# A Flamingo block on eight cores: probabilities times values in three f16 terms in every group, ternary clips on GpSimd, loads in another order

## The chip, the cores and the metric

One Trainium2 chip, all 8 cores. Every core runs the same program on its own sequence of a batch of 8, with all the weights loaded by every core. The time is device microseconds of the slowest core. Lower is better.

## The reference

Two layers of cross attention with a feed-forward block behind each, added to `x` (112 x 512 per core) through gates (tanh of two numbers per layer). Cut to what matters:

```python
# attention, 16 heads; kv_r = rope(ctx) is 375 x 128
q_hk  = (x_norm @ Wq.T)                  # 112 x 16 x 128
q_big = einsum(q_hk, w_kc_q)             # 112 x 16 x 384; layer 0: rope on it
q_r   = einsum(q_big, W_qr)              # 64 per head
k_r   = einsum(kv_r, W_kr)
attn  = softmax(q_r @ k_r.T)             # 112 x 375 per head
ctx_c = einsum(attn, kv_r)               # "probabilities times values"
out   = einsum(ctx_c, w_kc_kv) @ Wo.T

# feed-forward of layer 0 (512 -> 2048 -> 512), for both matrices
scale = clip(mean(abs(w)), 1e-8)
wq    = clip(round(w / scale), -1, 1) * scale      # ternary weights
xq    = clip(round(layer_norm(x) * 127 / max(abs(x))), -128, 127) / ...
```

The feed-forward block of layer 1 is dense with a gelu between.

## The kernel before

The 16 heads go in four groups (`GROUPS`) of four heads per layer; `G` counts the groups of both layers, 0 to 7. `step(G)` is written out once for each engine and holds softmax and values of group `G` and, on the side, the queries of group `G+1`. The order on each engine is by hand: a step's places take `extra` work from lists in the calls of `step` (`more(0)` to `more(5)` on VectorE, to `more(4)` on ScalarE). Semaphores tie the engines.

What a step of layer 0 does, by engine (lines of the profile):

- TensorE: scores of a head as three f16 products (L535), in between pieces of `qh` (L429, from `wq`), `qb` (L444, from `kcq`) and `out_` (L590, from `wo`); then `turn`, 12 transposes of the probabilities (L544); `pv`, probabilities times values; `qr_` of the next group (L473), `lat_` (L576), `qd_` (L520).
- VectorE: for each head the maximum (L1058), later reciprocal and product with the probabilities (L1063, L1065); `rope`, products of the queries with sine and cosine (L1072), two for each of three blocks `j`.
- ScalarE: the exponential (L796), and the copies out of PSUM: transposed probabilities (L832), `ctxT` (L900), `lat`, `qd`, `qhk`, `wt_sb`.
- GpSimd: the sums of the rope (L1319), and the powers of -1/2.

`pv` has two forms. For `G < SPLIT_PV` (3 before) it is three f32 products (L559), and ScalarE writes the transposed probabilities in f32. From there on values and probabilities are split in a high and a low f16 half: six products of the high probabilities (L563), three of the low ones (L567), and VectorE makes each low half by subtraction (`turned_low`, L1031). On VectorE `turned_low` stands between the second and the third block of the rope, and `qr_` on TensorE starts only when all three blocks are done.

`step(3)` also begins layer 1: `wt(4)`, `v_(4)`, `wt(5)` form products of weights (L487, L501), and `total(1)` (L602) spreads the sum of absolute weights over the partitions.

The ternary weights lie in 16 halves of 128 x 1024 (`ffn`). Each half passes three stages: absolute sum (ScalarE L842 or VectorE L1093), rounding by a multiply with an int32 result (`round_`, ScalarE L859), and the clip to -1..1 (`ternary`, VectorE L1117, int32 to bf16). Halves 0 to 7 (first matrix) need `inverse(0)`, the others `inverse(1)`; each inverse waits for all sums of its matrix. `out_` of group 3 ends in `add_attention` (L1174) on VectorE, then moments, the power on GpSimd (L1335), and the quantisation of the normalised `x` (L1224 to L1232), which the first ternary product (L725) waits for.

All loads are issued by SyncE in one written order, and each waits for its buffer. The list of the DMAs is one queue. `gates` (two numbers twice) is read with a broadcast to 128 partitions (L340). `b2` (the bias of the second matrix) goes to the buffer of the rope's table (L363), the two halves of `b1` to `ffn` (L367). GpSimd multiplies `b2` by the gate (L1332) before it takes the power.

Of the kernel before, what the change touches and what calls it, by code (L numbers as in the profile page):

```python
# [34 lines left out]
P = 128  # L35
# [13 lines left out]
ABS_ON_ACT = 12  # L49
# [11 lines left out]
SPLIT_PV = 3  # L61
# [5 lines left out]
def flamingo(nc, w, tab, out_d):  # L67
    with ExitStack() as ctx:
# [36 lines left out]
        gates = sb("gates", [P, 4], F32)  # L105
        half_neg = sb("half_neg", [P, 2], F32)
# [294 lines left out]
        def _(pe):  # L401
# [147 lines left out]
            def pv(G):  # L549
# [55 lines left out]
            def step(G):  # L605
# [30 lines left out]
                if last_of_0:  # L636
                    wt(GROUPS)
# [787 lines left out]
```

## Time and profile before

| what | us |
|---|---|
| runs | 229.68, 230.5, 219.25 (median 229.68) |
| the profiled execution | 218.88 |
| its span on the slowest core, core 4 | 217.1 |
| spans of the eight cores | 212.3 to 217.1 |
| busy on core 4: PE, DVE, ACT, POOL | 194.9, 124.2, 120.2, 15.7 |

The span is the time from the first to the last instruction of a core; 1.8 us lie around it. Busy shares are means over stages: layer 0's attention lasts to about 104 us, its feed-forward to 130, layer 1's attention to 199, and its feed-forward to the end.

### The profile page before, as it was taken

How to read it: one execution, taken by the hardware profiler on the slowest of the kernel's cores; microseconds unless marked ns; L12 is line 12 of the kernel's file. 1: busy time of each engine (PE TensorE's matmuls, PEld its weight loads, DVE VectorE, ACT ScalarE, POOL GpSimd, SP SyncE). 2: the span in 40 equal slices, each digit the busy share in tenths (PEclk: the TensorE clock that was granted, in tenths of full speed). 3: DMA queues.
4: the chain of work that ended last, by engine and by line, in shares of the span. 5: the costliest groups of instructions: out<-in, count | busy, mean ns of one | idle time of the engine just before them, and what ended most of it. 6: DMA issues, size and time to landing. Idle time of an engine off the chain costs nothing.

```text
span 217.1 us, 3777 instructions; the slowest of 8 cores (212.3 to 217.1 us)
## 1 busy us (share of the span) xinstructions
PE 194.9 (90%) x1518; PEld 156.7 (72%) x1518; DVE 124.2 (57%) x282; ACT 120.2 (55%) x239; POOL 15.7 (7%) x23
## 2 busy tenths in 40 slices
PE   8498999749999998599879788999999999998994
PEld 7397897738678773376647668986878876767983
DVE  1109383326324967845786855077987886926603
ACT  2010357963379558665946671258777597563810
POOL 1005004000400040001120100000000000000000
PEclk9759999996999999889979999999999999999999
DMA  4999999499999999939999979998602405010001
GB/s 96 247 339 320 326 347 317 153 336 336 318 352 342 325 343 352 363 95 246 282 340 279 328 257 326 319 326 349 242 0 62 183 0 196 8 34 0 3 3 42
DMA packets 10416, 49.54 MB, mean 228 GB/s; under 512 B 1552, under 2 KB 2160, under 8 KB 6432
## 3 DMA queue, kind: packets, MB, share of 16 engines
q1 hardware_dynamic: 10400, 49.31, 69.5%
q8 instruction: 12, 0.20, 0.3%
q14 instruction: 4, 0.03, 0.1%
HBM read 49.08 MB, written 0.23 MB: 227 GB/s over the span
## 4 chain that ended last, share of the span: by engine, by line
PE 35%; issue 31%; DMA 16%; DVE 9%; SPq 3%; ACT 3%; POOL 1%; POOLq 0%; DVEq 0%
DMA kcq<-in_kcq 13%; PE ps L590 5%; PE ps L429 4%; DMA wq<-in_wq 4%; PE ps L444 3%; PE ps L780 3%; PE ps L768 3%; PE ps L725 2%; PE ps L559 2%; PE ps L544 2%; PE ps L487 2%; SPq L340 2%; PE ps L473 2%; PE ps L576 1%; DVE stat L1252 1%
## 5 line engine op out<-in xcount | busy, mean ns | idle before, releaser
L429 PE MATMUL ps<-xnT,wq 128*128 128x112 f32 x256 | 34.6, 290 | 3.7 <-DMA wq<-in_wq 3.3
L429 PEld LDWEIGHTS ps<-xnT,wq 128*128 128x128 f32 x256 | 33.2, 205 | 5.0 <-DMA wq<-in_wq 3.9
L590 PE MATMUL ps<-wo,lat 128*112 128x384 f32 (+2 forms) x104 | 31.4, 434 | 0.2 <-ACT lat L803 0.2
L796 ACT ACTIVATE prob<-ps,mxn 112x375 f32<-112x375 f32 x32 | 18.2, 570 | 17.4 <-DVE mxn L1058 17.3
L1058 DVE TENSOR_REDUCE mxn<-ps 112x1 f32<-112x375 f32 x32 | 17.2, 546 | 17.0 <-PE ps L535 16.6
L535 PE MATMUL ps<-kvT,qd 128*112 128x375 f16 x96 | 20.8, 328 | 1.8 <-ACT prob L796 1.6
L590 PEld LDWEIGHTS ps<-wo,lat 128*112 128x112 f32 x104 | 15.9, 178 | 8.6 <-issue 2.4
L675 PE MATMUL ps<-ones 128*128 128x128 f32 x144 | 19.8, 297 | 1.0 <-POOL half_neg L1323 1.0
L1031 DVE SCALAR_TENSOR_TENSOR ffn<-ffn 128x512 f16<-128x512 f32 x32 | 20.2, 685 | 0.4
L675 PEld LDWEIGHTS ps<-ones 128*128 128x128 f32 x144 | 18.8, 211 | 1.3 <-POOL half_neg L1323 1.0
L1072 DVE TENSOR_TENSOR roped<-ps,ropeq 128x448 f32<-128x448 f32 (+1 forms) x30 | 13.7, 523 | 9.0 <-PE ps L457 8.8
L859 ACT ACTIVATE ffn<-ffn,stat 128x1024 int32<-128x1024 f32 x16 | 17.7, 1140 | 0.0
L832 ACT ACTIVATE probT<-ps 125x448 f16<-125x448 f32 (+1 forms) x24 | 11.3, 541 | 10.1 <-PE ps L544 10.1
L535 PEld LDWEIGHTS ps<-kvT,qd 128*112 128x112 f16 x96 | 11.1, 131 | 7.7 <-ACT prob L796 4.7
L1031 DVE SCALAR_TENSOR_TENSOR qd<-ps,qd 128x448 f16<-128x448 f32 x8 | 5.0, 624 | 20.1 <-ACT qd L817 20.1
L868 ACT ACTIVATE ffn<-ffn 128x1024 f16<-128x1024 f32 x16 | 16.0, 1049 | 0.0
L1319 POOL TENSOR_TENSOR roped<-roped 128x448 f32<-128x448 f32 (+1 forms) x10 | 9.9, 1013 | 62.9 <-DVE roped L1072 62.9
L1065 DVE TENSOR_SCALAR prob<-prob,rinv 112x375 f32<-112x375 f32 x32 | 13.3, 416 | 1.1
L444 PE MATMUL ps<-qhk,kcq 128*128 128x112 f32 x72 | 10.6, 309 | 3.3 <-DMA kcq<-in_kcq 3.1
L444 PEld LDWEIGHTS ps<-qhk,kcq 128*128 128x128 f32 x72 | 10.1, 221 | 4.2 <-DMA kcq<-in_kcq 3.4
L544 PEld LDWEIGHTS ps<-ident,prob 112*125 112x125 f32 x96 | 11.4, 191 | 1.9 <-DVE prob L1065 1.0
L842 ACT ACTIVATE ffn<-ffn 128x1024 bf16<-128x1024 f32 x12 | 12.5, 1046 | 0.0
(135 smaller groups left out, 277.0 us busy)
## 6 DMA issues: line engine op xcount, KB each, us to landing
ffn<-in_ffn SPq DMA_DIRECT2D x16, 1024.0 KB, 16.4
wo<-in_wo SPq DMA_DIRECT2D x8, 1024.0 KB, 13.0
wq<-in_wq SPq DMA_DIRECT2D x7, 1024.0 KB, 10.5
kcq<-in_kcq SPq DMA_DIRECT2D x8, 768.0 KB, 15.0
qrkr<-in_qrkr SPq DMA_DIRECT2D x4, 640.0 KB, 22.1
kckv<-in_kckv SPq DMA_DIRECT2D x8, 256.0 KB, 13.7
qrkr<-in_qrkr SPq DMA_DIRECT2D x4, 512.0 KB, 8.0
wq<-in_wq SPq DMA_DIRECT2D x4, 256.0 KB, 8.1
```

Source lines behind the costliest of these rows:

```text
L429: last = nc.tensor.matmul(ps[:, qh_bank(G, h), h * S:(h + 1) * S], wq[:, G % 2, h, c], xnT[:, c], start=(c == 0), stop=(c == DK - 1))
L444: last = nc.tensor.matmul(ps[:, QBB + j, h * S:(h + 1) * S], kcq[:, G % 2, at:at + P], qhk[:, h], start=True, stop=True)
L535: last = nc.tensor.matmul(ps[0:S, SC[h % 2], 0:L], qd16[:, i, at:at + S], kvT16[:, k], start=(t == 0), stop=(t == 2))
L544: last = nc.tensor.transpose(ps[0:LP, TRB[c], h * S:(h + 1) * S], prob[0:S, h, c * LP:(c + 1) * LP], ident[0:S, 0:S])
L590: last = nc.tensor.matmul(ps[0:S, bank, cols], lat[:, G % 2, h], wo[:, G % 2, h, cols], start=(first and h == 0), stop=(final and h == HG ...
L675: nc.tensor.matmul(ps[:, bank, 0:P], ones[:, :], ones[:, :], start=True, stop=True)
L796: nc.scalar.activation(prob[0:S, h, :], ps[0:S, SC[h % 2], 0:L], ACT.Exp, bias=mxn[0:S, h:h + 1], accum_out=rsum[0:S, h:h + 1]).then_inc(e ...
L859: nc.scalar.activation(whole(n)[:, half], raw(n)[:, half], ACT.Copy, scale=winv[:, g:g + 1]).then_inc(rounded, 1)
L868: nc.scalar.activation(ffn16[:, n, 0, half], raw(n)[:, half], ACT.Copy, scale=W_SCALE).then_inc(f1_high, 1)
L1031: return nc.vector.scalar_tensor_tensor(dst, src, scale, high, ALU.mult, ALU.subtract)
L1058: nc.vector.tensor_reduce(mxn[0:S, h:h + 1], ps[0:S, SC[h % 2], 0:L], AX_X, ALU.max, negate=True).then_inc(max_done, 1)
L1072: last = nc.vector.tensor_tensor(roped[:, dst, cols].rearrange("p (h s) -> p h s", h=count), ps[:, QBB + j if bank is None else bank, cols ...
```

## The change

- `SPLIT_PV` is 0: `pv` takes the f16 form in all groups, and `turned_low` runs in groups 0 to 2 too (nine more on VectorE). The split of the values moves to step 0.
- Absolute sums: ScalarE keeps 5 (halves 0, 2, 4, 6, 14), VectorE makes 11 instead of 4.
- Rounding: halves 0 to 11 on ScalarE, 12 to 15 on VectorE. All 16 clips are on GpSimd, between its other work.
- The gates come as one row, are spread by a product with ones and pass through tanh at the start.
- SyncE's order: `wq(2)` two megabytes and `kcq(2)` one megabyte of feed-forward weights earlier, the last of those later, `wq(4)` behind `kcq(6)` and `qrkr(6)`, and `b2` behind `b1`.
- Step 3: `wt(4)` stands before the last scores, `out_(2)` and `v_(4)` before `turn`, `total(1)` behind it.

The diff, cut to its core:

```diff
-SPLIT_PV = 3
+SPLIT_PV = 0
@@ block.sync
             load_qrkr(0)
+            for n, g in (("g_xattn", 0), ("g_ffn", 2)):
+                sp.dma_start(gates_row[:, g:g + 2], w[n]).then_inc(gates_in, 16)
...
-            load_ffn(0, 0, 3)
+            load_ffn(0, 0, 1)
             load_wq(2)
-            load_ffn(0, 3, 4)
-            for n, g in (("g_xattn", 0), ("g_ffn", 2)):
-                sp.dma_start(gates[:, g:g + 2], w[n].to_broadcast([P, 2])).then_inc(gates_in, 16)
+            load_ffn(0, 1, 3)
             load_kcq(2)
             load_wo(0)
+            load_ffn(0, 3, 4)
...
+            load_kcq(6)
+            load_qrkr(6)
             load_wq(4)
-            load_kcq(6)
-            sp.wait_ge(rope_mul, QK * GROUPS)
-            sp.dma_start(b2[0:S], w["b2"].to_broadcast([S, D])).then_inc(b2_in, 16)
-            load_qrkr(6)
             sp.wait_ge(terned, 2 * 2)
             for i in range(2):
                 sp.dma_start(b1[i][0:S], w["b1"][:, i * F // 2:(i + 1) * F // 2]
                              .to_broadcast([S, F // 2])).then_inc(b1_in, 16)
+            sp.wait_ge(rope_mul, QK * GROUPS)
+            sp.dma_start(b2[0:S], w["b2"].to_broadcast([S, D])).then_inc(b2_in, 16)
@@ block.tensor, step
+                if last_of_0:
+                    wt(GROUPS)
                 scores(G, 3)
-                if last_of_0:
-                    total(1)
...
                 if last_of_0:
-                    wt(GROUPS)
+                    out_(G - 1, (2,))
+                    v_(GROUPS)
                 turn(G)
+                if last_of_0:
+                    total(1)
@@ block.scalar, step (the lists of the steps are changed too)
-                more(3)
                 if last_of_0:
                     take_v(GROUPS)
+                more(3)
...
+                if last_of_0:
+                    more(5)
@@ block.vector
-            step(0, [[], [], [], [], [(qd_low, 1)], []])
-            step(1, [[], [], [(sum_abs, 0)], [(inverse, 0)], [(qd_low, 2)], []])
-            step(2, [[(ternary, 0)], [(kv_low, False)], [(ternary, 1)], [(ternary, 2)],
-                     [(absolute, 12), (absolute, 13), (qd_low, 3), (ternary, 3), (absolute, 14),
-                      (ternary, 4)], []])
+            step(0, [[], [(kv_low, False)], [], [], [(absolute, 1), (qd_low, 1)], []])
+            step(1, [[(absolute, 3)], [(absolute, 5)], [], [],
+                     [(absolute, 7), (sum_abs, 0), (qd_low, 2), (inverse, 0), (absolute, 8)], []])
+            step(2, [[(absolute, 9)], [], [], [],
+                     [(absolute, 10), (absolute, 11), (qd_low, 3), (absolute, 12), (absolute, 13)], []])
-            step(3, [[(absolute, 15)], [(sum_abs, 1)], [(inverse, 1)], [(ternary, 5)],
-                     [(ternary, 6), (ternary, 7), (ternary, 8), (ternary, 9), (add_first, 0),
-                      (ternary, 10)], []])
+            step(3, [[], [], [(absolute, 15), (sum_abs, 1)], [(inverse, 1)],
+                     [(round_, 12), (round_, 13), (round_, 14), (round_, 15), (add_first, 0)], []])
@@ block.gpsimd
+            rope_sums(1)
+            rope_sums(2)
+            clip(0, 3)
+            rope_sums(3)
+            clip(3, 8)
             pool.wait_ge(b2_in, 16)
             pool.wait_ge(gates_done, 1)
             nc.gpsimd.tensor_scalar(b2[0:S], b2[0:S], gates[0:S, 2:3], 1.0, ALU.mult,
                                     ALU.mult).then_inc(b2_gated, 1)
+            clip(8, 11)
             pool.wait_ge(f0_var, 1)
             nc.gpsimd.tensor_tensor(DD, VE, half_neg[0:S, 0:1], ALU.pow).then_inc(f0_pow, 1)
 
+            clip(11, 13)
```

Three places in the order of the instructions. First VectorE between the softmax of group 0 and the start of group 1, before:

```order
L1063 RECIPROCAL rinv<-rsum 112x1
L1065 TENSOR_SCALAR prob<-prob,rinv 112x375
L1072 TENSOR_TENSOR roped<-ps,ropeq 128x448 x6
L1031 SCALAR_TENSOR_TENSOR qd<-ps,qd 128x448
L1058 TENSOR_REDUCE mxn<-ps 112x1 x2
```

and now:

```order
L1036 SCALAR_TENSOR_TENSOR kvn<-kvn 125x384
L1068 RECIPROCAL rinv<-rsum 112x1
L1070 TENSOR_SCALAR prob<-prob,rinv 112x375
L1077 TENSOR_TENSOR roped<-ps,ropeq 128x448 x4
L1036 SCALAR_TENSOR_TENSOR probT<-ps,probT 125x448 x3
L1077 TENSOR_TENSOR roped<-ps,ropeq 128x448 x2
L1098 TENSOR_REDUCE stat<-ffn 128x1
L1036 SCALAR_TENSOR_TENSOR qd<-ps,qd 128x448
L1063 TENSOR_REDUCE mxn<-ps 112x1 x2
```

The three low halves stand before the last two products of the rope, and an absolute sum behind them. Second, GpSimd from the rope's sums (`roped`) to the power for layer 0's feed-forward (`stat`), before:

```order
L1319 TENSOR_TENSOR roped<-roped 128x448 x6
L1332 TENSOR_SCALAR ropeq<-ropeq,gates 112x512
L1335 TENSOR_TENSOR stat<-stat,half_neg 112x1
L1339 TENSOR_TENSOR x<-x,ropeq 112x512
L1341 TENSOR_TENSOR stat<-stat,half_neg 112x2
```

and now (`ropeq` holds `b2` here):

```order
L1317 TENSOR_TENSOR roped<-roped 128x448 x4
L1335 TENSOR_SCALAR ffn<-ffn 128x1024 x3
L1317 TENSOR_TENSOR roped<-roped 128x448 x2
L1335 TENSOR_SCALAR ffn<-ffn 128x1024 x5
L1345 TENSOR_SCALAR ropeq<-ropeq,gates 112x512
L1335 TENSOR_SCALAR ffn<-ffn 128x1024 x3
L1349 TENSOR_TENSOR stat<-stat,half_neg 112x1
L1335 TENSOR_SCALAR ffn<-ffn 128x1024 x2
L1354 TENSOR_TENSOR x<-x,ropeq 112x512
L1335 TENSOR_SCALAR ffn<-ffn 128x1024 x3
L1357 TENSOR_TENSOR stat<-stat,half_neg 112x2
```

Three clips stand between the product with `b2` and the power, and two right behind the power. Third, SyncE's queue from `wo(3)` on, before:

```order
L315 DMA wo<-in_wo 128x2048
L288 DMA wq<-in_wq 128x2048
L296 DMA kcq<-in_kcq 128x1536
L363 DMA ropeq<-in_b 112x512
L304 DMA qrkr<-in_qrkr 128x1024
L367 DMA ffn<-in_b 112x1024 x2
```

and now:

```order
L317 DMA wo<-in_wo 128x2048
L298 DMA kcq<-in_kcq 128x1536
L306 DMA qrkr<-in_qrkr 128x1024
L290 DMA wq<-in_wq 128x2048
L369 DMA ffn<-in_b 112x1024 x2
L372 DMA ropeq<-in_b 112x512
```

`b2` (the DMA into `ropeq`) has moved from the third place to the last.

## Rows read from the trace of the kernel before

**Rows 1.** Spans and mean granted clock of two of the eight cores
```profile
core 4: 217.1 us, clock 0.960
core 6: 213.0 us, clock 0.968
```

**Rows 2.** Timeline of core 4, TensorE: start, us, engine, line; idle before in brackets
```profile
39.88 1.15 PE L429 MATMUL ps<-xnT,wq 128*128 128x112 f32 x8 [1.13 <-DMA wq<-in_wq]
...
48.20 1.15 PE L444 MATMUL ps<-qhk,kcq 128*128 128x112 f32 x8 [3.09 <-DMA kcq<-in_kcq]
...
49.69 3.54 PE L444 MATMUL ps<-qhk,kcq 128*128 128x112 f32 x16
...
70.63 1.93 PE L444 MATMUL ps<-qhk,kcq 128*128 128x112 f32 x16
```

**Rows 3.** Windows of core 4: busy by engine, then PEclk, DMA share, GB/s
```profile
41.00:42.00 1.00, 1.00 (x11) 0.95 (x8) 0.46 (x1) 1.00 (x3) 0.00 (x0) 1.00 0.19 62
...
50.00:51.00 1.00, 1.00 (x7) 1.00 (x7) 0.96 (x3) 0.48 (x2) 0.00 (x0) 0.50 0.98 336
```

**Rows 4.** The chain that ended last (start, us, what)
```profile
20.57 27.59 DMA kcq<-in_kcq
```

**Rows 5.** The page's DMA issues: KB, us to landing
```profile
gates<-in_g_ffn SPq DMA_DIRECT2D x1, 1.0 KB, 27.5
```

**Rows 6.** Timeline of core 4, end of step 0
```profile
31.18 3.27 DVE L1072 TENSOR_TENSOR roped<-ps,ropeq 128x448 f32<-128x448 f32 x6
...
32.91 2.45 PE L559 MATMUL ps<-probT,kvn 125*128 125x448 f32 x6
...
35.29 1.47 PE L473 MATMUL ps<-roped,qrkr 128*64 128x112 f32 x26
```

**Rows 7.** Timeline of core 4, step 3: the f16 form of pv
```profile
95.08 1.69 DVE L1031 SCALAR_TENSOR_TENSOR probT<-ps,probT 125x448 f16<-125x448 f32 x3 [3.71 <-ACT probT L832]
...
95.92 1.31 PE L563 MATMUL ps<-probT,kvn 125*128 125x448 f16 x6
...
97.07 0.73 PE L567 MATMUL ps<-probT,kvn 125*128 125x448 f16 x3
```

**Rows 8.** Groups by line and form: busy us, mean ns of one
```profile
L1117 DVE TENSOR_SCALAR ffn<-ffn 128x1024 bf16<-128x1024 int32 x16 | 11.1, 720 | 0.8 <-ACT ffn L859 0.8
...
L1093 DVE TENSOR_REDUCE stat<-ffn 128x1 f32<-128x1024 f32 x4 | 4.8, 1212 | 0.0
```

**Rows 9.** Timeline of core 4, step 3 to the end of its output
```profile
90.44 0.48 PE L602 MATMUL ps<-stat,ones 128*128 128x1 f32 x2 [1.62 <-DVE stat L1100]
90.85 2.83 PE L487 MATMUL ps<-kcq,qrkr 128*64 128x128 f32 x24
...
93.60 1.74 PE L544 MATMUL ps<-ident,prob 112*125 112x112 f32 x12
...
101.22 0.54 ACT L803 ACTIVATE lat<-ps 128x448 f32<-128x448 f32 x1 [2.30 <-PE ps L576]
...
104.83 0.62 DVE L1174 SCALAR_TENSOR_TENSOR x<-ps,gates,x 112x384 f32<-112x384 f32 x1 [0.96 <-PE ps L590]
```

**Rows 10.** Timeline of core 4, GpSimd and VectorE around layer 0's feed-forward
```profile
101.34 0.69 POOL L1332 TENSOR_SCALAR ropeq<-ropeq,gates 112x512 f32<-112x512 f32 x1 [23.02 <-DMA ropeq<-in_b]
...
107.27 0.72 POOL L1335 TENSOR_TENSOR stat<-stat,half_neg 112x1 f32<-112x1 f32 x1 [5.24 <-DVE stat L1222]
...
108.92 0.48 DVE L1231 TENSOR_SCALAR roped<-roped,stat 112x512 f32<-112x512 f32 x1
...
109.44 0.43 DVE L1232 TENSOR_SCALAR xn<-roped 112x512 bf16<-112x512 f32 x1
```

**Rows 11.** Windows of core 4 where the DMA queue runs dry, and while b2 loads
```profile
93.00:94.00 1.00, 1.00 (x10) 0.67 (x7) 0.00 (x0) 0.28 (x1) 0.00 (x0) 0.50 0.08 33
...
99.00:100.00 1.00, 1.00 (x8) 0.48 (x5) 0.78 (x2) 0.00 (x0) 0.00 (x0) 1.00 0.75 37
```

**Rows 12.** Two lines, GpSimd's rope sums and a VectorE product: ns min/median/max
```profile
L1319 POOL TENSOR_TENSOR roped<-roped x10: 658/1126/1514, 17.5 to 77.2; 128x448 f32<-128x448 f32 x6, 128x224 f32<-128x224 f32 x4
...
L1203 DVE TENSOR_TENSOR lat<-lat,v_sb x2: 346/576/805, 20.3 to 21.0; 125x192 f32<-125x192 f32 x2
```

More of the change, by code:

```diff
@@ L481, in wt @@
                 loaded(pe, qrkr_in, G)
+                if G == GROUPS + 1:
+                    pe.wait_ge(inv_made, 2)
                 for pair in range(HG // 2):
@@ L651, in step @@
                     qr_(n)
-                if last_of_0:
-                    out_(G - 1, (2,))
                 if ly == 0:
@@ L659, in step @@
                     qd_(n)
+                if G == 1:
+                    total(0)
                 if G == 0:
@@ L699, in _ @@
             keep_warm(WARM_ROPE, QHB)
+            pe.wait_ge(gates_in, 32)
+            nc.tensor.matmul(ps[:, QHB, 0:4], ones[0:1, :], gates_row[:, :], start=True,
+                             stop=True).then_inc(gates_spread, 1)
             qr_(0)
@@ L888, in step @@
                 exp(G, 3)
-                more(2)
                 if last_of_0:
                     take_wt(GROUPS)
+                more(2)
                 if queries and ly == 1:
@@ L932, in _ @@
                                  ACT.Copy).then_inc(qh_out, 1)
+            act.wait_ge(gates_spread, 1)
+            nc.scalar.activation(gates[:, :], ps[:, QHB, 0:4], ACT.Tanh).then_inc(gates_done, 1)
             take_qr(0)
@@ L1096, in sum_abs @@
             def sum_abs(g):
-                dve.wait_ge(absed, (2 * UP, ABS_ON_ACT)[g])
-                if g == 1:
-                    dve.wait_ge(absed_dve, 2 * CHUNKS - ABS_ON_ACT)
+                on_act = sum(i < 2 * UP * (g + 1) for i in ABS_ON_ACT)
+                dve.wait_ge(absed, on_act)
+                dve.wait_ge(absed_dve, 2 * UP * (g + 1) - on_act)
                 nc.vector.reduce_sum(asum2[:, g:g + 1], asum[:, 2 * g * UP:2 * (g + 1) * UP],
@@ L1111, in inverse, with round_ @@
                 dve.sem_inc(inv_made, 1)
-            def ternary(i):
-                n, half, _ = weights_of(i)
-                dve.wait_ge(rounded, i + 1)
-                nc.vector.tensor_scalar(tern(n)[:, half], whole(n)[:, half], 1.0, -1.0, ALU.min,
-                                        ALU.max).then_inc(terned, 1)
+            def round_(i):
+                n, half, g = weights_of(i)
+                nc.vector.tensor_scalar(whole(n)[:, half], raw(n)[:, half], winv[:, g:g + 1], None,
+                                        ALU.mult).then_inc(dve_rounded, 1)
             def w_low(i):
@@ L1327, in _, with clip @@
             rope_sums(0, slice(N // 2, N))
-            for G in range(1, GROUPS):
-                rope_sums(G)
+            def clip(lo, hi):
+                for i in range(lo, hi):
+                    n, half, _ = weights_of(i)
+                    if i < ROUNDED_ON_ACT:
+                        pool.wait_ge(rounded, i + 1)
+                    else:
+                        pool.wait_ge(dve_rounded, i + 1 - ROUNDED_ON_ACT)
+                    if i >= 4:
+                        pool.wait_ge(terned, i - 3)
+                    nc.gpsimd.tensor_scalar(tern(n)[:, half], whole(n)[:, half], 1.0, -1.0, ALU.min,
+                                            ALU.max).then_inc(terned, 1)
+            rope_sums(1)
[3 more added lines that the diff above has]
+            clip(3, 8)
             pool.wait_ge(b2_in, 16)
@@ L1339, in _ @@
             nc.gpsimd.tensor_tensor(x[0:S, :], x[0:S, :], b2[0:S], ALU.add).then_inc(xb_made, 1)
+            clip(13, 16)
             pool.wait_ge(hvar, 1)
```

51 lines of the change are left out of this document (19 added, 32 removed).

## The prediction

> **What bounds the kernel now.** I read the cores first, then the windows of the slowest one, then the chain of waits, then the timeline at each place that the diff touches. The slowest core is core 4 with 217.1 us; core 6 needs 213.0 [rows 1], and the others lie near it (212.3 to 215.5). What only core 4 suffers is therefore worth at most some four microseconds.
>
> TensorE is busy for 194.9 of 217.1 us, so a gain must come from its pauses. Layer 0 holds nearly all of those that the change can reach. The chain of waits has one long link there: the DMA of `kcq(2)`, issued at 20.57, landed 27.59 us later, at 48.16 [rows 4]. TensorE stood 3.09 us for it, and 1.13 us for `wq(2)` before [rows 2]. The DMA engines are nearly always full up to 90 us, except about 39 to 45 us, where their share falls to 0.19 [rows 3], in one of six such windows. At just that time the two broadcasts of the gates lie at the head of the queue: the second was issued at 18.5 and took 27.5 us to land [rows 5]. The other pause is in step 3: TensorE waits 1.62 us for the sum of absolute weights [rows 9], after shorter waits for VectorE and ScalarE. Behind it comes a serial chain, from the last `out_` (104.83) over the moments and a power on GpSimd to the quantised `x` (109.44 + 0.43) [rows 9, 10]. From there on the change only takes work off engines that wait there anyway. So I sum up to that quantised `x`, and keep what follows at the 107.2 us that core 4 has from there to its end.
>
> **The loads.** `wq(2)` moves 2 MiB and `kcq(2)` 1 MiB forward in the queue. At 336 GB/s [rows 3] one MiB is 3.1 us. `kcq(2)` then lands at 45.0, just when TensorE before began to wait for it, and earlier by what the broadcast cost. Both waits go: 1.1 + 3.1. After the long wait the granted clock was 0.50, which is 1.2 GHz [rows 3], and 16 products of `qb` took 3.54 us instead of 1.93 [rows 2]: 1.6 more. Together -5.8 on core 4. On a core like core 6 these waits are about 1.1 us. What is late next is `wo(0)`, 3.1 us behind `kcq(2)`, at about 48 for a use at about 48: taken as nothing, at most 1.
>
> **Values in f16.** As products alone the new form saves a little: nine in 97.07 + 0.73 - 95.92 = 1.9 us, against 2.45 [rows 6, 7]. But the next thing on TensorE is `qr_`, and it waits for the third block of the rope. VectorE's six products end at 31.18 + 3.27 = 34.45, and `qr_` started at 35.29 [rows 6]. Now three low halves, 1.69 us [rows 7], stand before the last two, and the split of the values some 0.3 before all: the rope ends at 36.4, and `qr_` starts 1.2 late. Group 1 has an absolute sum of 1.2 us (mean 1212 ns) [rows 8] before its last normalisation, and the rope there had waited for `inverse(0)`, which is moved: I take +0.9. In group 2 a clip of 0.72 [rows 8] leaves VectorE's path: 1.7 less 0.7 less the slack, +0.3. Together +2.4, the bounds -1.5 (three times 0.5 gained) and +5.
>
> **Step 3.** Without `total(1)` in the way, `wt(4)` (2.83 us, at half clock [rows 9]) runs while the softmax chain goes on, and `out_(2)` and `v_(4)` run before `turn`. VectorE's chain of four heads sets `turn`: I come to 91.2 for 93.60. Behind it some 1.7 us of products are already done and `wt(5)` is not held by the values; ScalarE's copy of `lat` comes at about 96.9 instead of 101.22 [rows 9]. That is -4.3. TensorE's clock may stay at its upper level there, which this sum supposes for `wt(4)`; if not, 1.3 of it go.
>
> Left to itself, core 4 would be 5.8 - 2.4 + 4.3 = 7.7 us early at 104.83, thus at 97.1, and would want the power on GpSimd at about 99.6.
>
> **The clips on GpSimd.** No row shows this operation there. The nearest is the product with one tensor input, 0.69 us for 512 elements [rows 10]: 1.39 by proportion, and less if a part of it is fixed. From above, the rope's sum with two inputs, 1126 ns for 448 elements [rows 12], gives 2.6. The clip has one input, so I take 1.3. VectorE loses 16 x 0.72 = 11.5 us and gains seven sums (8.5), nine low halves (5.1) and four roundings (3), ScalarE loses about 13: none of this is on the path except as counted above.
>
> What counts is the order. Before, GpSimd multiplied `b2` when it landed (101.34) and then waited for the power's input until 107.27 [rows 10]. Now `b2` is last behind `kcq(6)`, `qrkr(6)`, `wq(4)` and `b1`, and between it and the power stand three clips. Its landing: before, the queue was dry by 93 [rows 11], with everything up to `wq(4)`. Now 1.25 MiB more stand in front of `wq(4)`, 3.9 us, less what the gates' gap gives back (3.5 on core 4, 1 to 1.5 elsewhere, by adding up the windows that rows 3 samples). Then `b1` and `b2`, 1.15 MB, whose broadcasts are slow (37 GB/s at a share of 0.75 while `b2` loads [rows 11]): 4.5, and some 1.5 for the tail. That is 99.4 on core 4, 101.5 elsewhere; I take 100.5. Then 0.7 for the product, 3 x 1.3 for the clips, 0.7 for the power [rows 10]: 105.8. The step that the early output had won is mostly given back: VectorE's L1231 can start at 106.0, where it was 108.92 [rows 10], -2.9 instead of -7.7.
>
> Right behind the power GpSimd starts clip 11, just when VectorE wants L1231 and L1232. Do the two disturb each other? VectorE's product of 192 elements took 346 ns alone, and 805 while a rope sum of GpSimd ran; that sum's kind varies from 658 ns up, too [rows 12]. So I add one clip, 1.3: -1.6, the bounds 0 and 2.6. The Trainium skill says more (SBUF — State Buffer, "Who interferes with whom"): the two engines share one pair of ports as an exclusive lock, and a VectorE instruction in its two-port mode, which `tensor_scalar` can take, blocks or is blocked for a whole GpSimd instruction. By that rule L1231 and L1232 can each lose a clip. Rows 12 agree with it for two inputs; that a clip does so no row shows.
>
> **The sum.** Core 4: 217.1 - 1.6 = 215.5. A core like core 6 reached L1231 4.1 us earlier (213.0 against 217.1), at 104.8; now it waits for the same `b2`, and comes to 106.0 + 1.3: +2.5, again 215.5. The slowest of eight has the latest `b2`; for that I add 0.5: 216.0, with the 1.8 around it 217.8 us. Beside the profiled execution (218.88) that is 0.5% less. The median of the three runs shown, 229.68, lies higher; the third of them, 219.25, is like the profiled one, and my figure belongs beside these two.
>
> **Rivals.** (1) `b2` comes before it matters, or the queue behind it is quicker: the power is then ready at about 101.5, as the output and the clips allow, 4.4 us earlier than I say: 213.4. For it: the dry queue [rows 11] shows that the DMA engines have room, and clips 8 to 10 could be done early. Against it: all three stand behind `b2` in program order. (2) The other side: the clip costs 2.6 us, as two inputs do [rows 12]. Then clips 8 to 10 cost 3.9 more, and one blocked instruction of VectorE 1.3 more, and the second one with it 0.9: 223.9. It decides over my case from about 2 us a clip. Against it: the 0.69 for 512 elements. (3) The port rule in full, all through: clips and the probabilities' products or roundings meet in steps 2 and 3, and L1232 is blocked as well, some three clips' time, +3.7: 221.5. For it rows 12; against it, GpSimd has pauses at most of these places. (4) The f16 form gains after all, -1.5 instead of +2.4: while `b2` sets the time this changes nothing, and with (1) it gives 209.5; I hold it inside (1).
>
> **How the numbers follow.** My case 0.50, own range 214.3 to 221. Rival 1 0.24, rival 2 0.14, rival 3 0.12. The lower end, 211.5, lets in most of rival 1; the upper, 223.5, rival 3 and the edge of rival 2. A measurement here can tell about 2% from no change, so the bounds are 214.5 and 223.3. Faster: 0.24 of rival 1 and 0.03 of mine, 0.27. Slower: 0.12 of rival 2 and 0.04 of rival 3, 0.16. The rest, 0.57, is within 2%.
>
> **What would show it.** Right: no wait of TensorE for `kcq(2)` or `wq(2)` and no dip of the DMA share near 40 us; `qr_(1)` waiting for the rope; `turn` of step 3 two microseconds earlier; GpSimd waiting for `b2`, the power directly behind clip 10, and L1231 longer or later than the power's end; a clip near 1.3 us. Wrong: GpSimd waiting for VectorE's variance before the power (then rival 1), clips above 2 us (rival 2), roundings or probability products well above their times (rival 3), or a wait that I don't name, such as TensorE for the gates at the start or for `wo(0)`.

## The result and the profile after

The changed kernel takes 221.53 us (median; its four runs lie between 221.16 and 224.85), the kernel before 224.47 beside it (218.76 to 230.5). Ratios leave out runs in which some cores were granted a lower clock for their whole second half, while medians contain them; of done_first_again, f32_two_groups, after_f32_pv and sum_before_turn the paths (defined below) are used and not the times, as their chip granted 0.81 of TensorE's clock from about 97 us on to two to eight cores in all of their 22 runs but one of after_f32_pv, for a reason that stays open. The ratio is 1.0109, with the interval 1.0071 to 1.0147: slower by 1.1%. The forecast was 217.8.

The profiled execution took 221.66 us. Its cores, against [rows 1]:

```profile
core 0: 219.2 us, clock 0.953
...
core 5: 215.2 us, clock 0.967
```

First the loads. The window of core 4 in which the queue had been nearly idle [rows 3]; the last columns are PEclk, DMA share and GB/s:

```profile
41.00:42.00 1.00, 1.00 (x9) 0.74 (x8) 0.54 (x2) 0.62 (x2) 0.00 (x0) 1.00 1.06 342
```

The DMA engines are full there, and on the same core `qb(2)` starts without a wait for a DMA, where it had been 3.09 us [rows 2]:

```profile
45.47 0.78 PE L448 MATMUL ps<-qhk,kcq 128*128 128x112 f32 x5 [0.20 <-issue]
```

The end of step 0 on core 0, timeline, answering to [rows 6]:

```profile
30.77 2.21 DVE L1077 TENSOR_TENSOR roped<-ps,ropeq 128x448 f32<-128x448 f32 x4
...
32.89 1.68 DVE L1036 SCALAR_TENSOR_TENSOR probT<-ps,probT 125x448 f16<-125x448 f32 x3
...
34.49 1.14 DVE L1077 TENSOR_TENSOR roped<-ps,ropeq 128x448 f32<-128x448 f32 x2
...
35.78 1.75 PE L477 MATMUL ps<-roped,qrkr 128*64 128x112 f32 x32 [0.79 <-DVE roped L1077]
```

The low halves stand between the blocks of the rope, and `qr_` waits for the last block. The same wait is 0.74 us in step 1 and 0.36 in step 2.

Step 3 on core 0, answering to [rows 9]:

```profile
82.08 1.53 PE L493 MATMUL ps<-kcq,qrkr 128*64 128x128 f32 x24
...
86.49 1.56 PE L550 MATMUL ps<-ident,prob 112*125 112x112 f32 x12
...
92.65 0.55 ACT L809 ACTIVATE lat<-ps 128x448 f32<-128x448 f32 x1 [1.02 <-PE ps L580]
...
96.29 0.62 DVE L1178 SCALAR_TENSOR_TENSOR x<-ps,gates,x 112x384 f32<-112x384 f32 x1 [2.03 <-PE ps L594]
```

`wt(4)` runs ahead of the last scores at full clock (1.53 us, where the rows before had 2.83), and the output of layer 0's attention is there at 96.29. On core 4 it is there at 97.04, where it had been 104.83. Up to here everything has gone forward by about eight microseconds.

Then GpSimd, VectorE and TensorE of core 0 over the quantisation, answering to [rows 10]:

```profile
98.49 0.15 DVE L1225 TENSOR_SCALAR stat<-stat 112x1 f32<-112x1 f32 x1
...
104.53 0.70 POOL L1345 TENSOR_SCALAR ropeq<-ropeq,gates 112x512 f32<-112x512 f32 x1 [12.93 <-DMA ropeq<-in_b]
105.19 3.05 POOL L1335 TENSOR_SCALAR ffn<-ffn 128x1024 bf16<-128x1024 int32 x3
108.20 0.56 POOL L1349 TENSOR_TENSOR stat<-stat,half_neg 112x1 f32<-112x1 f32 x1
108.73 2.05 POOL L1335 TENSOR_SCALAR ffn<-ffn 128x1024 bf16<-128x1024 int32 x2
108.87 0.92 DVE L1233 SCALAR_TENSOR_TENSOR stat<-stat 112x1 f32<-112x1 f32 x1 [8.73 <-POOL stat L1349]
109.82 1.25 DVE L1234 TENSOR_SCALAR roped<-roped,stat 112x512 f32<-112x512 f32 x1
111.10 0.43 DVE L1235 TENSOR_SCALAR xn<-roped 112x512 bf16<-112x512 f32 x1
...
111.59 0.55 PE L723 MATMUL ps<-identb,xn 112*128 112x112 bf16 x4 [12.46 <-DVE xn L1235]
```

The variance is ready at 98.64. GpSimd has waited 12.93 us for `b2`, whose load landed at about 104.5, multiplies it, does three clips and takes the power at 108.20. VectorE stands 8.73 us for the power, TensorE 12.46. Then two clips run beside the three instructions of VectorE that are left, and L1234 takes 1.25 us where its counterpart took 0.48 [rows 10]. The page's DMA issues (KB, us to landing) say how long `b2` was under way:

```profile
ropeq<-in_b SPq DMA_DIRECT2D x1, 224.0 KB, 16.1
```

It was issued at 88.39. The clips as a group (count, duration ns min/median/max), answering to [rows 8]:

```profile
L1335 POOL TENSOR_SCALAR ffn<-ffn x16: 1037/1042/1363, 60.3 to 114.9; 128x1024 bf16<-128x1024 int32 x16
```

**How cores are compared below.** When the first loads land differs between cores and runs (27.9 to 33.5 us for the first product of the rope in step 0), and the slowest core's time carries this. So I also measure each core's path from that product (30.77 on core 0 above, L1072 in [rows 6]) to the quantised `x` (111.10 above, L1232 in [rows 10]): 80.33 us on core 0. Means over the eight cores, from the timelines of one profiled execution of each kernel, each to the start of the instruction:

| kernel | to `turn` of step 3 | to the copy of `lat` | to the power | to the quantised `x` |
|---|---|---|---|---|
| before | 59.5 | 67.8 | 73.8 | 76.0 (74.1 to 78.6) |
| changed | 55.7 | 61.9 | 76.3 | 79.2 (77.8 to 81.8) |
| power_first | 55.7 | 61.9 | 68.0 | 71.4 |
| b2_early | 55.7 | 61.9 | 68.0 | 71.3 |
| no_clip_behind | 55.7 | 61.9 | 75.2 | 76.6 |
| clips_done_first | 55.7 | 61.9 | 68.0 | 70.1 |
| f32_pv | 54.6 | 60.7 | 66.8 | 69.0 |
| f32_two_groups | 54.5 | 60.6 | 66.7 | 68.9 |
| rope_before_lows | 56.3 | 62.5 | 68.6 | 70.7 |
| old_early_loads | 56.7 | 62.9 | 69.0 | 71.2 |
| sum_before_turn | 58.4 | 65.1 | 71.3 | 73.5 |
| after_f32_pv | 54.6 | 60.8 | 76.8 | 79.7 |
| before_gates_row | 59.0 | 67.7 | 73.8 | 76.0 (73.9 to 78.4) |

Where no load is waited for, the cores of a kernel agree (70.13 to 70.15 us in clips_done_first); and so do executions (done_first_again and done_first_third, the same kernel, have 70.2 and 70.1); so half a microsecond is seen here, which the time of the slowest core hides. Where a load is waited for, as in the first two rows, the path varies by several microseconds between cores, and its mean is that of one execution.

### The profile page after: what moved, and what is told of

Read it like the earlier page. It is cut to its first block, busy times and chain, and to the rows that moved or that the text cites. A ratio compares the mean times of both kernels' runs of the same rounds, so it can differ in the third digit from the quotient of the medians.

```text
span 219.2 us, 3806 instructions; the slowest of 8 cores (215.2 to 219.2 us)
## 1 busy us (share of the span) xinstructions
PE 191.4 (87%) x1529; PEld 153.1 (70%) x1529; DVE 131.5 (60%) x286; ACT 109.7 (50%) x221; POOL 31.5 (14%) x39
## 4 chain that ended last, share of the span: by engine, by line
issue 44%; PE 27%; DVE 16%; POOL 5%; DMA 3%; ACT 2%; SPq 1%; POOLq 0%; DVEq 0%
PE ps L433 7%; DVE roped L1077 5%; POOL ffn L1335 3%; DMA wq<-in_wq 3%; PE ps L786 3%; PE ps L774 3%; PE ps L731 3%; PE ps L541 2%; PE ps L477 2%; DVE probT L1036 1%; DVE stat L1252 1%; DVE prob L1070 1%; PE ps L687 1%; PE ps L448 1%; PE ps L580 1%
## 5 line engine op out<-in xcount | busy, mean ns | idle before, releaser
L1335 POOL TENSOR_SCALAR ffn<-ffn 128x1024 bf16<-128x1024 int32 x16 | 16.8, 1061 | 23.6 <-ACT ffn L865 23.6
L838 ACT ACTIVATE probT<-ps 125x448 f16<-125x448 f32 x24 | 11.3, 541 | 10.0 <-PE ps L550 10.0
L1036 DVE SCALAR_TENSOR_TENSOR probT<-ps,probT 125x448 f16<-125x448 f32 x24 | 13.5, 615 | 2.1 <-ACT probT L838 2.1
L865 ACT ACTIVATE ffn<-ffn,stat 128x1024 int32<-128x1024 f32 x12 | 13.3, 1144 | 1.1 <-DVEq L1116 1.1
L1098 DVE TENSOR_REDUCE stat<-ffn 128x1 f32<-128x1024 f32 x11 | 13.1, 1208 | 0.1
L1312 POOL TENSOR_TENSOR stat<-stat,half_neg 112x1 f32<-112x1 f32 x3 | 1.6, 545 | 78.3 <-DVE stat L1029 78.3
```

Source lines behind the costliest of these rows:

```text
L865: nc.scalar.activation(whole(n)[:, half], raw(n)[:, half], ACT.Copy, scale=winv[:, g:g + 1]).then_inc(rounded, 1)
L1036: return nc.vector.scalar_tensor_tensor(dst, src, scale, high, ALU.mult, ALU.subtract)
L1335: nc.gpsimd.tensor_scalar(tern(n)[:, half], whole(n)[:, half], 1.0, -1.0, ALU.min, ALU.max).then_inc(terned, 1)
```

## The experiments

Each ratio is to the kernel before on the same chip; times of different chips are not compared to less than a per cent.

### What holds the power

**power_first.** In the changed kernel `b2`'s product goes behind the power and two clips.

```diff
             clip(3, 8)
-            pool.wait_ge(b2_in, 16)
-            ...  (product of b2)
             clip(8, 11)
             pool.wait_ge(f0_var, 1)
             (power)
             clip(11, 13)
+            pool.wait_ge(b2_in, 16)
+            ...  (product of b2)
```

> The kernel after, with one edit on GpSimd: the product with b2 moves behind the power and clips 11 and 12, so that nothing before the power waits for b2. Theory A (b2's landing holds the power, and the three clips behind it add their time): the power is taken when VectorE's variance is there, about 98.6 us on the slowest core where it was 108.2, with the clash of clips 11 and 12 with VectorE (1.5 us) kept; the span falls by about 9 us, to 209 to 212, ratio to before about 0.97. Theory B (the feed-forward would start late anyway, since b1 lands at 102.5 and the other loads are late too): the power comes early but the products of layer 0's feed-forward or what follows wait for loads; the span falls by 4 us at most, ratio 0.99 to 1.01.

Measured: 213.96 us (212.65 to 214.81), ratio 0.9687 [0.9598, 0.9776]. Core 7:

```profile
100.56 0.15 DVE L1225 TENSOR_SCALAR stat<-stat 112x1 f32<-112x1 f32 x1
100.80 0.72 POOL L1345 TENSOR_TENSOR stat<-stat,half_neg 112x1 f32<-112x1 f32 x1 [2.07 <-DVE stat L1225]
101.49 2.04 POOL L1335 TENSOR_SCALAR ffn<-ffn 128x1024 bf16<-128x1024 int32 x2
102.25 1.30 DVE L1233 SCALAR_TENSOR_TENSOR stat<-stat 112x1 f32<-112x1 f32 x1
```

GpSimd now waits for VectorE, not for `b2`, and the power starts 0.09 us behind the variance. One place in GpSimd's order is worth some 7.6 us. What is left of the clash is seen here too: L1233, one element in each partition, takes 1.30 us beside the clips.

**b2_early.** GpSimd's order is that of the changed kernel; SyncE issues `b2` ahead of `kcq(6)`.

```diff
+            sp.wait_ge(rope_mul, QK * GROUPS)
+            sp.dma_start(b2[0:S], ...)
             load_kcq(6)
             load_qrkr(6)
             load_wq(4)
             (b1)
-            sp.wait_ge(rope_mul, QK * GROUPS)
-            sp.dma_start(b2[0:S], ...)
```

> The kernel after, with one edit in SyncE's order: b2 is issued before kcq(6), qrkr(6), wq(4) and b1; GpSimd's order stays. Theory A: b2 lands by about 90 us, clips 8 to 10 follow the roundings (done by about 97), the power is taken at about 98.6; clips 11 and 12 still clash with VectorE. The span is that of the kernel with the power first within 1 us, about 210 to 212. Theory B as there: 4 us at most.

Measured: 212.67 us (212.21 to 214.83), ratio 0.9653 [0.9538, 0.9768]. The product runs at 91.24 on core 0, with no wait, and the three clips are done before the variance. The two cures agree within 0.1 us on the path (71.4 and 71.3): the late landing and the order together make the loss, and taking away either ends it.

**no_clip_behind.** Only the clips behind the power go, and come after `b2`'s addition.

```diff
-            clip(11, 13)
             (addition of b2)
-            clip(13, 16)
+            clip(11, 16)
```

> The kernel after, with clips 11 and 12 moved behind the quantised x and the addition of b2, so that b2 still holds the power but no clip runs beside the two VectorE instructions behind it. Clash as read: VectorE's L1233 takes 0.16 us and L1234 0.48 us again, the span falls by 1.5 us, ratio about 1.004. Rival (they are long for another reason): nothing changes, ratio 1.011.

Measured: 219.44 us (219.04 to 232.31), ratio 0.9942 [0.9893, 0.9992]. Core 2:

```profile
104.02 0.70 POOL L1345 TENSOR_SCALAR ropeq<-ropeq,gates 112x512 f32<-112x512 f32 x1 [12.34 <-DMA ropeq<-in_b]
104.68 3.05 POOL L1335 TENSOR_SCALAR ffn<-ffn 128x1024 bf16<-128x1024 int32 x3
107.70 0.56 POOL L1349 TENSOR_TENSOR stat<-stat,half_neg 112x1 f32<-112x1 f32 x1
108.36 0.16 DVE L1233 SCALAR_TENSOR_TENSOR stat<-stat 112x1 f32<-112x1 f32 x1 [8.13 <-POOL stat L1349]
108.56 0.49 DVE L1234 TENSOR_SCALAR roped<-roped,stat 112x512 f32<-112x512 f32 x1
109.08 0.43 DVE L1235 TENSOR_SCALAR xn<-roped 112x512 bf16<-112x512 f32 x1
```

From the power's start to L1235's it is 1.38 us here and 2.90 in the changed kernel (111.10 - 108.20), so the clash costs 1.5. The mean path is 2.6 us shorter, not 1.5; the other 1.1 lie ahead of the power (75.2 against 76.3), where `b2` came earlier in this execution.

**clips_done_first.** Clips 8 to 12 stand before the power, `b2` directly behind it.

```diff
             clip(3, 8)
+            clip(8, 13)
+            pool.wait_ge(f0_var, 1)
+            (power)
             (wait for b2, product)
-            clip(8, 11)
-            pool.wait_ge(f0_var, 1)
-            (power)
-            clip(11, 13)
```

> As the kernel with the power first, but clips 8 to 12 all stand before the power and the product with b2 directly behind it, so no clip runs while VectorE quantises x. Theory A with the clash as read (VectorE's 0.92 and 1.25 us are 0.16 and 0.48 of work and the rest is blocking by a clip): 1.5 us less than with the power first, if clips 8 to 12 are done by the time of the variance, as the roundings' end at 96.6 lets me expect. Rival: the longer times come from something else, such as VectorE's late wake; then both take the same time within 0.5 us.

Measured: 211.24 us (210.78 to 211.91), ratio 0.9566 [0.9487, 0.9645]. Core 2:

```profile
99.70 0.71 POOL L1345 TENSOR_TENSOR stat<-stat,half_neg 112x1 f32<-112x1 f32 x1
101.16 0.16 DVE L1233 SCALAR_TENSOR_TENSOR stat<-stat 112x1 f32<-112x1 f32 x1
...
102.27 0.70 POOL L1349 TENSOR_SCALAR ropeq<-ropeq,gates 112x512 f32<-112x512 f32 x1 [1.85 <-DMA ropeq<-in_b]
```

`b2` is as late as ever, but what waits for it now nobody waits for. Against the changed kernel the path is 9.1 us shorter, the time 10.3.

### The other parts, one at a time, from clips_done_first

**f32_pv.** `SPLIT_PV` is 3 instead of 0.

> This is clips_done_first (211.24 us) with the f32 form of probabilities times values back in groups 0 to 2; layer 1 keeps the f16 form. Theory A, the step of the prediction: the low halves stand ahead of the rope's last block on VectorE and hold qr_, so the f16 form costs 2.4 us over three groups; without it the waits of qr_ for the rope (0.79, 0.74, 0.36 us after the change) go, the products take 2.45 instead of 1.9 us, and the time falls by 1 to 2.4 us, to about 209 to 210. Rival B, the f16 form gains: three times 0.5 us less of products outweighs the waits, and undoing it costs 0.5 to 1.5 us, so 212 to 213. Rival C: both cancel, within 0.5 us of clips_done_first.

Measured: 212.15 us (210.18 to 212.57), ratio 0.9702 [0.964, 0.9763]. The end of step 0, core 0:

```profile
30.16 3.27 DVE L1077 TENSOR_TENSOR roped<-ps,ropeq 128x448 f32<-128x448 f32 x6
...
31.73 2.45 PE L563 MATMUL ps<-probT,kvn 125*128 125x448 f32 x6
...
34.10 1.81 PE L477 MATMUL ps<-roped,qrkr 128*64 128x112 f32 x32
```

No wait of `qr_` for the rope is left. From the first transpose of `turn` to `qr_` the f16 form took 4.75, 4.87 and 4.38 us in groups 0 to 2, the f32 form 3.68, 4.61 and 4.51: it costs 1.07 and 0.26, and gains 0.13. The path is 1.15 us shorter. The times of two chips (this and 211.24) don't show it; a comparison on one chip is below.

**rope_before_lows.** The rope's third block goes ahead of `turned_low`.

```diff
                     rope_of(n, 1)
+                    rope_of(n, 2)
                 if G >= SPLIT_PV:
                     for c in range(LC):
                         turned_low(G, c)
                 more(3)
-                if roping:
-                    rope_of(n, 2)
```

> clips_done_first with one change: on VectorE the rope's third block stands ahead of the three low halves, so qr_ no longer waits behind them. Theory A: the waits of qr_ for the rope (0.79, 0.74, 0.36 us) go and the time falls by 1 to 1.9 us, to about 209.5 to 210. Rival B: pv's products with the low halves now wait for VectorE instead (the low halves end 1.1 us later, and the nine products take 1.9 us), so the wait moves from qr_ to pv and the time stays within 0.5 us of clips_done_first, or gets worse.

Measured: 212.27 us (211.83 to 212.82), ratio 0.9727 [0.9689, 0.9764]. Core 0, step 0:

```profile
34.43 0.36 PE L571 MATMUL ps<-probT,kvn 125*128 125x448 f16 x1 [0.94 <-DVE probT L1036]
...
35.78 1.75 PE L477 MATMUL ps<-roped,qrkr 128*64 128x112 f32 x32
```

The wait has moved from `qr_` to the products with the low halves, and the path is 0.6 us longer. Rival B holds: VectorE's own work sets this place in both orders that were tried, and the other one is no cure.

**old_early_loads.** The early loads stand in the order of before; the gates stay one row.

> clips_done_first with the early loads in the order of before (three parts of ffn ahead of wq(2), the last ahead of kcq(2)); the gates stay one row. Theory A, as predicted: wq(2) lands 2 MiB later and kcq(2) 1 MiB (3.1 us) later, TensorE waits for both again, 1 to 2 us in all since the gates' gap stays closed, with up to 1.6 us for the lower clock behind it: 212.5 to 215. Rival B: the gates' broadcasts alone had made the waits of before, and the order is worth nothing: within 0.5 us of clips_done_first.

Measured: 211.28 us (210.74 to 212.36), ratio 0.9682 [0.9625, 0.9739]. Core 1:

```profile
39.80 1.15 PE L432 MATMUL ps<-xnT,wq 128*128 128x112 f32 x8 [1.07 <-DMA wq<-in_wq]
...
46.08 1.15 PE L447 MATMUL ps<-qhk,kcq 128*128 128x112 f32 x8 [1.04 <-DMA kcq<-in_kcq]
```

Both waits are back on five cores, and one of them on two others. On the mean the path is 1.0 us longer (0 to 1.9); the time doesn't show it.

**before_gates_row.** The kernel before, with the gates alone changed.

```diff
-                sp.dma_start(gates[:, g:g + 2], w[n].to_broadcast([P, 2])).then_inc(gates_in, 16)
+                sp.dma_start(gates_row[:, g:g + 2], w[n]).then_inc(gates_in, 16)
...
+            nc.tensor.matmul(ps[:, QHB, 0:4], ones[0:1, :], gates_row[:, :], start=True,
+                             stop=True).then_inc(gates_spread, 1)
```

> The kernel before with only the gates changed: one row each, loaded early, spread by a product with ones, tanh at the start. Theory A: the two broadcasts made the DMA share's dip at 39 to 45 us (by adding up the windows 1 to 3.5 us of lost transfer); without them kcq(2) lands 1 to 3.5 us earlier, TensorE's wait for it (3.09 us on the slowest core) mostly goes, and the clock does not fall to 0.50 behind it: 1 to 4 us less, 215 to 218 against 218.9. Rival B: the dip has another cause, and the share falls there as before: within 0.5 us of the kernel before.

Measured: 218.18 us (216.21 to 228.52), ratio 0.9916 [0.9861, 0.9971]. Core 4, the window of [rows 3]:

```profile
41.00:42.00 1.00, 1.00 (x10) 0.94 (x9) 0.41 (x1) 1.00 (x5) 0.00 (x0) 1.00 1.03 343
```

The dip is gone, from 62 to 343 GB/s on core 4: two DMAs of 1 KB each had made it. Core 4 was the worst case. In the ten windows from 36 to 46 us the lowest DMA share of the kernel before is 0.13 on core 4 and 0.56 to 0.74 on the seven others; here it is 0.80 or more on all eight. On core 4 the wait for `kcq(2)` is 0.39 us. But the mean path is 76.0 as before: cores 4 and 6 need 73.9, cores 1, 5 and 7 77.6 to 78.4. The windows show where the latter lose: core 1 waits 3.08 us for `wq(2)` and is then granted 0.50 of the clock (1.2 GHz) from 40 to 45 us, and in step 3 cores 5 and 7 are at 0.50 for some ten and six microseconds, cores 4 and 6 for three. Only the slowest core's time, 0.8% less, is better.

**sum_before_turn.** `wt(4)` and the spreading of the sum go back behind the last scores, ahead of `turn`.

```diff
+                scores(G, 3)
                 if last_of_0:
                     wt(GROUPS)
-                scores(G, 3)
+                    total(1)
...
                 turn(G)
-                if last_of_0:
-                    total(1)
```

> clips_done_first with the spreading of the sum of absolute weights ahead of turn on TensorE, behind the last scores and wt(4), as the kernel before had it (wt(4) moved with it). Theory A, the step of the prediction: this wait (1.62 us before) was worth moving, it comes back with 1 to 1.7 us, and TensorE's pause lets its clock fall to 0.50 in some cores: 212.5 to 214. Rival B: VectorE now sums earlier than turn is due, so the wait is short: within 0.5 us of clips_done_first.

Core 3, timeline:

```profile
87.13 0.59 PE L605 MATMUL ps<-stat,ones 128*128 128x1 f32 x2 [2.35 <-DVE stat L1104]
87.58 2.03 PE L594 MATMUL ps<-wo,lat 128*112 128x512 f32 x2
...
90.69 2.86 PE L550 MATMUL ps<-ident,prob 112*125 112x112 f32 x12
```

TensorE waits 2.35 us for VectorE's sum, on every core. On core 3 it then runs at its lower level: two products of `out_` take 2.03 us instead of 1.02, `turn` 2.86 instead of 1.56. The path is 3.4 us longer on the mean (1.9 to 5.2): theory A, with twice the price. The cores tell the two parts of it apart. On cores 1 and 4 the granted clock stays at 1.00 behind the wait, and the path is 1.9 us longer; on the six others it falls to 0.50 for three to seven microseconds, and the path is 3.2 to 5.2 us longer. The time of 227.96 us, ratio 1.0405 [1.033, 1.0479], is one of those not used.

### The two losses together, and the best version

**after_f32_pv.** The changed kernel itself with `SPLIT_PV` 3.

> The changed kernel (clips and b2's product where they were) with the f32 form back in groups 0 to 2. Theory A: the landing of b2 and the three clips hold the power, so 1.2 us less on TensorE's path is hidden: 221.4 us, within 0.7 us of the changed kernel, and GpSimd waits longer for b2. Rival B: b2's load follows the path, since b1's halves wait for work of step 3 before they are issued; then the gain comes through: 220.2 us.

The output comes 1.1 us earlier, the power does not (76.8 against 76.3), and GpSimd waits 14.44 us for `b2` on core 0 instead of 12.93. The lowest of its times is 221.44 (median 230.97), its one run without the lower clock, beside 221.16 to 221.66 of the changed kernel. Theory A: while `b2` holds the power, the f16 form costs nothing.

**f32_two_groups**, `SPLIT_PV` 2 in clips_done_first, and **done_first_again**:

> clips_done_first with the f32 form of probabilities times values in groups 0 and 1 alone. From the first transpose of turn to qr_ the f16 form took 4.75, 4.87 and 4.38 us in groups 0, 1 and 2, the f32 form 3.68, 4.61 and 4.51 us. Theory A, TensorE's path alone counts: 1.3 us less than clips_done_first up to the quantised x, 209.5 to 210.5 us. Rival B: the gain up to the quantised x is there, but the slowest core is set by how late its first loads land (up to 4 us apart between cores), so the time is within 0.5 us of clips_done_first, and only the mean span falls.

> The same kernel as clips_done_first, once more, beside the three others of this call. Without noise between chips it gives 211.2 us and a ratio near 0.957 to the kernel before; on the chip of f32_pv and old_early_loads, where the kernel before ran at 218.49 us, the order of 0.968 to 0.973 for its variants would say that its own ratio there is 0.965 to 0.97.

Paths 68.9 and 70.2 us, so the 1.3 us are there. The times, 224.09 (ratio 1.0237 [1.0134, 1.0339]) and 223.38 us (1.022 [1.0139, 1.0301]), are not used; the windows of done_first_again, core 0, show it (the third number from the end is the granted clock):

```profile
96.00:97.00 1.00, 1.00 (x13) 0.75 (x13) 0.93 (x3) 1.00 (x1) 1.00 (x2) 1.00 0.92 199
...
120.00:121.00 1.00, 1.00 (x8) 0.78 (x8) 0.00 (x0) 0.98 (x2) 0.00 (x0) 0.81 1.04 311
```

On that chip neither version is faster than the kernel before, five of whose eleven runs there, 217.94 to 220.28 us, had no such clock. Both kernels were timed on another chip too, by its number the one on which clips_done_first had run.

> The same kernel as f32_two_groups, on another chip. Its path from the rope of group 1 to the quantised x is 68.87 us on every core, where clips_done_first has 70.14. Theory A: where the clock is granted as in the first runs of clips_done_first, this gives 1.3 us less than that kernel beside it, about 210 us, and a ratio to the kernel before of 0.95 to 0.965. Rival B: the granted clock of 0.81 behind 97 us, seen in the last runs, belongs to this kind of kernel and comes again: 222 to 226 us.

> The same kernel as clips_done_first, beside f32_two_again. Theory A: 211.2 us, ratio 0.95 to 0.97, as the first time. Rival B: the granted clock of 0.81 behind 97 us comes again: 222 to 225 us, and the first result belongs to its chip alone.

Measured: f32_two_again 211.29 us (208.81 to 222.21), ratio 0.9602 [0.9544, 0.966]; done_first_third 211.81 us (211.16 to 212.66), ratio 0.9668 [0.9633, 0.9703]. The edit to GpSimd's order gives its 3 to 4% again, and rival B, that the low clock belongs to these kernels wherever they run, falls; that they meet it on some chips and the kernel before less often is not ruled out. Two f32 groups give 1.3 us on the path and lead by 0.7% of before's time (0.9668 - 0.9602), though the intervals overlap, so that in time the lead is not shown. By its path this is the best version: the change with its clips ahead of the power, and its f16 values only from group 2 on.

## Why the prediction was wrong

**The loads: right in kind, the 5.8 us not shown.** There is no wait for `wq(2)` or `kcq(2)` and no dip near 40 us on any core. The order is worth 1.0 us on the mean core (old_early_loads). Up to the copy of `lat` the path of core 4 falls from 70.0 to 61.9 us, but that of core 1 falls more, from 70.4: core 1 had waited 2.42 us for `wq(2)` and 0.85 for `kcq(2)`, so not all other cores were like core 6, with its 1.1.

**Values in f16: right in sign, half in size.** Forecast +2.4 from +1.2, +0.9 and +0.3, measured +1.1, +0.3 and -0.1. Group 0, where a row gave every term, is off by 0.1.

**Step 3: the direction right, the exact output time luck.** The output on core 4 was forecast at 97.1 and came at 97.04, but the f16 form costs 1.25 us less than forecast, so the loads and step 3 together gave as much less than their 10.1. At the copy of `lat`, moving the sum and `wt(4)` is worth 3.2 us (65.1 - 61.9) of the 5.9 between the two kernels (67.8 - 61.9), and the order of the loads 1.0, while the f16 form takes 1.15; the rest, 2.8 us, was not tried apart. What the prediction named for `wt(4)` alone holds for all of step 3: the clock. In the kernel before, behind TensorE's waits there, every core is granted 0.50 for three to nine microseconds, core 1 from 86 to 95; in the changed kernel no core is below 1.00 in any window from 30 to 101 us. Core 1, before and after (the third number from the end is the granted clock):

```profile
87.00:88.00 1.00, 1.00 (x14) 1.00 (x12) 0.09 (x2) 0.00 (x0) 0.00 (x0) 0.50 0.75 270
...
87.00:88.00 1.00, 1.00 (x11) 0.81 (x10) 0.78 (x3) 1.00 (x3) 0.00 (x0) 1.00 0.87 342
```

**The landing of `b2`: the step that failed.** I took 100.5, from 99.4 on core 4 and 101.5 elsewhere. Its product started at 101.64 to 104.53, at 104.17 on core 4: 3.7 late there, 2.8 on the mean (103.3). The sum had two terms: `wq(4)` landed by 93.4 on core 4 and 95.5 elsewhere, then `b1` and `b2` in 4.5 us and "some 1.5 for the tail". It is the first that was too small. `wq(4)` on core 4, issue and time to landing, before:

```profile
83.56 0.43 SPq L288 DMA_DIRECT2D wq<-in_wq  x1
DMA to landing us min/median/max: 10.5/10.5/10.5
```

and in the changed kernel:

```profile
87.72 0.43 SPq L290 DMA_DIRECT2D wq<-in_wq  x1
DMA to landing us min/median/max: 11.8/11.8/11.8
```

It landed at 94.1 before and at 99.5 now, 5.4 us later, where I had allowed 0.4: 3.9 for the 1.25 MiB put ahead of it, less 3.5 given back by the gates' gap. On the mean of the cores it is 5.6 us later (98.6 against 93.0). The gap gave back little: `wo(3)`, the last load ahead of the changed order, landed 0.8 us earlier on core 4 and 0.3 on the mean. Behind `wq(4)` the biases took 4.1 to 5.8 us, 4.6 on the mean, where I had 6.0 with the tail, so their own slowness is not what failed the sum. On core 4 `b2` was issued at 89.65, before `wo(3)` had landed at 90.9, so SyncE was not what held it either: it stood in a full queue behind `kcq(6)`, `qrkr(6)`, `wq(4)` and `b1`. Core 0's engines are 0.55 to 1.53 busy in every window from 88 to 105 us, where the queue of core 4 had been dry before [rows 11]. The fullest of them:

```profile
98.00:99.00 1.00, 1.00 (x22) 0.88 (x17) 0.93 (x4) 0.48 (x1) 0.00 (x0) 1.00 1.53 129
```

b2_early agrees: issued ahead of `kcq(6)`, at 78.73 on core 0, `b2` is there when GpSimd comes to it at 91.24. Why the 1.25 MiB cost more than 3.9 us stays open. A load's landing is that of its last part: of the sixteen semaphore increments of `wq(4)` on core 4 the middle one came at 96.3 and the last at 99.5.

**The clips behind `b2`: right.** Rival 1, `b2` in time, is what b2_early makes true, and gives 212.67 where I had 213.4. In the changed kernel it failed because `b2` landed 3 us or more behind the variance (98.64 on core 0), and for the reason given: all three clips stood behind `b2` in program order. A clip took 1.04 us, not 1.3, which gave back 0.8.

**The clash: right in size, too small in reach.** Forecast 1.3, measured 1.5 with both clips behind a late power, and 1.1 in power_first (3.30 us from the power's start to L1235's, against 2.17 in clips_done_first). I expected the wide L1234 to be blocked; L1233 with one element was too. The rule of the Trainium skill (SBUF — State Buffer, "Who interferes with whom"), an exclusive lock on the shared ports, agrees with the trace: the two clips end at about 109.76 and 110.78, L1233 at 109.79 (108.87 + 0.92), L1234 at 111.07 (109.82 + 1.25), though the 0.29 us from the second clip's end to L1234's are less than the 0.48 that it takes alone. That L1235 would be blocked as well was seen once in power_first (0.72 us on core 7 beside `b2`'s product) and not in the changed kernel.

**The sum.** On core 4 I had L1235 at 107.8 (109.44 - 1.6) and it came at 110.72: +3.7 for `b2`, -0.8 for the clips, -0.1 for the power, +0.2 for the clash. From the end of L1235 on it took 106.9 us (218.1 - 111.15), 0.3 less than the 107.2 supposed. At L1235 core 4 has +1.3 instead of -1.6, and over its span +1.0 instead of -1.6 (218.1 against 217.1), and the sign of the whole with it, since every other core has a late `b2` too: their paths grew by 0.9 to 7.7 us. The rest of the miss is that the slowest core, core 0, is 1.1 us above core 4, where I had added 0.5, and that 2.5 us lie around its span, not 1.8: 217.8 + 2.6 + 0.6 + 0.7 = 221.7. All of the 7.7 us that the prediction had seen won at the output was given back at one wait.

**The other rivals.** Rival 2 falls with the 1.04 us of a clip. Rival 3 named 221.5, which is the time measured, but by luck: the late `b2` makes it, and not three more blockings. Of those, the trace of core 0 has one product with the probabilities at 0.82 us instead of 0.42 and one rounding on VectorE at 1.53 instead of 0.74 beside clips, and L1235 at its usual 0.43. Rival 4 falls: the f16 form costs 1.15 us.

## What to carry to other kernels

Before a wait goes in front of work on an engine, name the latest thing that wait can be: a product with a bias, needed only behind the quantisation, stood ahead of the power for which VectorE, ScalarE and TensorE waited, and a better place for it and the clips turned 1% slower into 3 to 4% faster, on the chips that grant the full clock. A landing time worked out from bytes at the full rate was a lower bound here: in a queue that stayed full, 1.25 MiB more ahead of `wq(4)` moved it by 5.6 us on the mean. A wait can cost more than its length: behind TensorE's 2.35 us for a sum, the six cores whose clock fell lost 1.3 to 3.3 us more than the two whose clock held. And order GpSimd so that it is idle when VectorE runs the last instructions of a serial chain, however small these are.

## What the hardware showed unexpectedly

- A clip of 128 x 1024 from int32 to bf16 takes 1.04 us on GpSimd and 0.68 to 0.72 on VectorE [rows 8]: half as much again, where I had 1.39 and 2.6 from other operations and took 1.3.
- A one-element VectorE instruction, 0.16 us alone, took 0.92 to 1.30 beside a GpSimd clip.
- Two broadcasts of eight bytes to 128 partitions held the DMA engines back on every core. On core 4 this lasted four microseconds (62 GB/s at a share of 0.19 in one of them, and 343 without the broadcasts); on the seven others the lowest window had a share of 0.56 to 0.74, and 0.80 or more without them.
- A load's sixteen semaphore increments can lie far apart: for `b2` in the changed kernel the first came at 99.4 and the last at 104.1 on core 4.
